# q and k projected a chunk ahead, states one chunk behind, constants in one load, x1 transposed by DMA

## What was changed

The first pass is reordered: in iteration ci TensorE does q and k of ci + 1, V of ci and the state of ci - 1, and ScalarE's order follows. The wk load is two DMAs in place of four, and seven loads of constants (two of them weights of the router) become one of 128 x 58, laid out on the host. The x1 transposes leave TensorE and ScalarE; 16 DMA transposes on the SyncE queue take them over, four before the load of residual rows 8, and four in each of three blocks once the last h group of the block is computed. The stores are issued between them. The numbers of the groups in the feed-forward part (`g_h`, `g_r`) and the order list lose the transposes.

```diff
         def _(eng):
-            for j in range(4):
-                eng.dma_start(wstage[0][:, 512 * j:512 * (j + 1)],
-                              d["wk"][:, 512 * j:512 * (j + 1)]).then_inc(s["wk%d" % j], 16)
-            for off, nm, n in ((C_GB, "gamma", 16), (C_GB + 16, "beta", 16), (C_M, "cmask", 1), (C_BP2, "bp2", 8)):
-                eng.dma_start(CF[:, off:off + n], d[nm].broadcast_to([128, n])).then_inc(s["cst"], 16)
-            for off, nm, n in ((C_XL, "xl", 8), (C_WP2, "wp2", 8), (C_BP1, "bp1", 1)):
-                eng.dma_start(CF[:, off:off + n], d[nm]).then_inc(s["cst"], 16)
+            for j in range(2):
+                eng.dma_start(wstage[0][:, 1024 * j:1024 * (j + 1)],
+                              d["wk"][:, 1024 * j:1024 * (j + 1)]).then_inc(s["wk%d" % j], 16)
+
+            eng.dma_start(CF[:, C_GB:C_GB + 58], d["cst"]).then_inc(s["cst"], 16)
 
...
+            def transposes(sc):
+
+                for tc in range(4):
+                    eng.dma_start_transpose(x1t3[:, :, 128 * tc:128 * (tc + 1)],
+                                            vx[4 * sc + tc][:, 0:1024]).then_inc(s["xt"], 16)
+
...
+                if i == 8:
+
+                    eng.wait_ge(s["t_ps"], T_AT["rt", 1] + 1)
+                    transposes(0)
                 eng.dma_start(xr[i % 3], d["xres"][128 * i:128 * (i + 1), :]).then_inc(s["xr%d" % (i % 3)], 16)
-            for i in range(NO):
+
+            def store(i):
                 eng.wait_ge(s["y"], i + 1)
                 eng.dma_start(out_h[128 * i:128 * (i + 1), :],
                               YO[:, 1024 * (i % 2):1024 * (i % 2 + 1)]).then_inc(s["st%d" % (i % 2)], 16)
+
+            for sc in range(4):
+                if sc < 3:
+
+                    eng.wait_ge(s["x1"], 4 * sc + 8)
+                    eng.wait_ge(s["g_ps"], g_h(sc, 15) + 1)
+                    transposes(sc + 1)
+                for i in range(4 * sc - 1 if sc > 0 else 0, 4 * sc + 3 if sc < 3 else NO):
+                    store(i)
             eng.wait_ge(s["st0"], 8 * 16)
...
                 n = q_n(ci)
+                eng.wait_ge(xsem[ci % NX], 16 * (ci // NX + 1))
+                if ci == NO:
+                    eng.wait_ge(s["wqc"], 4)
...
-            def project(ci):
+            def v_proj(ci):
                 x = xt[ci % NX]
-                eng.wait_ge(xsem[ci % NX], 16 * (ci // NX + 1))
-                if ci == NO:
-                    eng.wait_ge(s["wqc"], 4)
-                qk(ci)
                 for w in range(2):
...
+
             begin()
+            qk(2)
+            state(0)
             for ci in range(2, 2 * NO):
-                project(ci)
+                if ci != LAST and ci + 1 < 2 * NO:
+                    qk(ci + 1)
                 if ci == LAST:
 
                     eng.wait_ge(s["cr"], LAST)
...
                         ins = eng.matmul(qkb[(LAST + 1) % 2][0:1, 0:256], rtb[:, k:k + 1], wqk3[:, k, 0:256],
                                          start=(k == 0), stop=(k == 7))
                     ins.then_inc(s["qk_ps"], 1)
-                state(ci - 2)
+                v_proj(ci)
+                if ci == LAST:
+                    qk(ci + 1)
+                if ci < 2 * NO - 1:
+                    state(ci - 1)
...
             for sc in range(4):
-                if sc > 0:
-                    eng.wait_ge(s["g"], g_x1T(sc - 1, 3) + 1)
+                eng.wait_ge(s["xt"], 64 * (sc + 1))
                 for ft in range(16):
                     g = guse(g_h(sc, ft))
                     for k in range(8):
                         ins = eng.matmul(g, W1E[:, 2048 * k + 128 * ft:2048 * k + 128 * (ft + 1)], x1t3[:, k, :],
                                          start=(k == 0), stop=(k == 7))
                     ins.then_inc(s["g_ps"], 1)
-                if sc < 3:
-                    for tc in range(4):
-                        g = guse(g_x1T(sc, tc))
-                        x1T(g.bitcast(BF16), 4 * sc + 4 + tc).then_inc(s["g_ps"], 1)
                 if sc == 0:
                     eng.wait_ge(s["w2"], 16 * 16)
                 for dt in range(8):
...
-            for ci in range(2 * NO):
-                project(ci)
+            square(0)
+            root(0)
+            square(1)
+            v_out(0)
+            root(1)
+            v_out(1)
+            square(2)
+            root(2)
+            for ci in range(2, 2 * NO):
...
+                elif ci + 1 < 2 * NO:
+                    square(ci + 1)
+                v_out(ci)
+                if ci == LAST:
+                    square(ci + 1)
+                if ci + 1 < 2 * NO:
+                    root(ci + 1)
+                if NO <= ci < 2 * NO - 1:
+                    prefix(ci - NO)
...
-                if i >= 12:
-                    x1T(tuse("x1T", i - 12).bitcast(BF16), i - 12).then_inc(s["t"], 1)
...
-                if sc < 3:
-                    for tc in range(4):
-                        x1T(gwait(g_x1T(sc, tc)).bitcast(BF16), tc).then_inc(s["g"], 1)
```

More of the change, by code:

```diff
@@ L29 @@
 HEAD = [POS.index(p) for p in range(H)]
-C_SC, C_ME, C_MO, C_M, C_OMM, C_EPS, C_EPS4 = 0, 1, 2, 3, 4, 5, 6
-C_M8, C_GB, C_XL, C_WP2, C_BP1, C_BP2, C_B1, C_B2 = 8, 268, 300, 308, 316, 317, 325, 341
-C_E8, C_ONE, C_N = 349, 357, 485
+C_SC, C_ME, C_MO, C_OMM, C_EPS, C_EPS4 = 0, 1, 2, 4, 5, 6
+C_M8, C_GB, C_XL, C_WP2, C_BP1, C_BP2, C_M, C_B1, C_B2 = 8, 268, 300, 308, 316, 317, 325, 326, 342
+C_E8, C_ONE, C_N = 350, 358, 486
 T_ORDER = [("kq", 0), ("qfT", 0), ("qfT", 1), ("rt", 0)]
@@ L45 @@
     T_ORDER += [("rt", {1: 3, 2: 5}[_i])] if _i in (1, 2) else []
-    T_ORDER += [("x1T", _i - 12)] if _i >= 12 else []
 T_AT = {u: n for n, u in enumerate(T_ORDER)}
@@ L73, in g_h @@
 def g_h(st, ft):
-    return 28 * st + ft
-def g_x1T(st, tc):
-    return 28 * st + 16 + tc
+    return 24 * st + ft
 def g_r(st, dt):
-    return 28 * st + (20 if st < 3 else 16) + dt
+    return 24 * st + 16 + dt
 SEMS = ("iota setup cst wo wo2_0 wo2_1 qf_last one wkc wqc qk_ps v_ps st_ps sq var std cr v kf pre pre8 stot "
         "sfree qf8 eo eoz xlb t_ps t s_ps s p_ps p qf mask var1 std1 rstd1 x1 wp rt1 rt2 rt3 rt4 rt5 idx bias "
-        "w2 g_ps g bo xb var2 std2 rstd2 y st0 st1 m0 wk0 wk1 wk2 wk3 wq0 wq1 wq2 wq3 wv0 wv1 wv2 wv3 "
-        "x0 x1b x2 x3 x4 x5 xr0 xr1 xr2 w1").split()
+        "w2 g_ps g bo xb var2 std2 rstd2 y st0 st1 m0 wk0 wk1 wq0 wq1 wq2 wq3 wv0 wv1 wv2 wv3 "
+        "x0 x1b x2 x3 x4 x5 xr0 xr1 xr2 w1 xt").split()
 def build_nc():
@@ L95, in build_nc @@
     for name, shape in [
[L96 to L99, removed]
+        ("xo", [NO, 128, 1024]), ("xw", [NO, 128, 1024]), ("xres", [T // 2, D]), ("cst", [128, 58]),
+        ("wq", [128, 2048]), ("wk", [128, 2048]), ("wv", [128, 8192]), ("wo", [128, 8192]),
+        ("wp1", [128, 1024]),
         ("W1", [E * 1024, F]), ("W2", [E * F, D]), ("b1", [E * 128, 16]), ("b2", [E * 128, 8]),
@@ L189, in build_nc @@
         gb = sb + tb
+        x1t3 = X1T[:].rearrange("p (k t) -> p k t", t=512)
         xsem = [s[n] for n in ("x0", "x1b", "x2", "x3", "x4", "x5")]
@@ L509, in wo @@
                     ins.then_inc(s["p_ps"], 1)
[L511 to L516, removed]
             def router(n):
@@ L620, in _ @@
                     router(2 * i + 1)
-                if i >= 12:
-                    x1T(tuse("x1T", i - 12).bitcast(BF16), i - 12).then_inc(s["t_ps"], 1)
             wo(NO - 1, 0)
             wo(NO - 1, 1)
-            x1t3 = X1T[:].rearrange("p (k t) -> p k t", t=512)
             def guse(n):
@@ L675, in _, with square @@
         def _(eng):
-            def project(ci):
+            def square(ci):
                 c0 = 256 if ci < NO else 0
@@ L682, in project, with root, v_out @@
                 eng.activation(sqb[:, c0:512], qkb[n % 2][:, c0:512], AF.Square).then_inc(s["sq"], 1)
+            def root(ci):
+                c0 = 256 if ci < NO else 0
+                eng.wait_ge(s["var"], q_n(ci) + 1)
+                eng.activation(tmp[:, c0 // 16:32], st[:, 32 + c0 // 16:64], AF.Sqrt, bias=CF[:, C_EPS:C_EPS + 1],
+                               scale=1.0 / 16).then_inc(s["std"], 1)
+            def v_out(ci):
                 for w in range(2):
@@ L690, in project @@
                              vb[n % 3].rearrange("p (h c) -> p h c", c=64)).then_inc(s["v"], 1)
-                eng.wait_ge(s["var"], q_n(ci) + 1)
-                eng.activation(tmp[:, c0 // 16:32], st[:, 32 + c0 // 16:64], AF.Sqrt, bias=CF[:, C_EPS:C_EPS + 1],
-                               scale=1.0 / 16).then_inc(s["std"], 1)
             def prefix(j):
@@ L717, in _ @@
                     eng.activation(sql, qkb[(LAST + 1) % 2][0:1, 0:256], AF.Square).then_inc(s["sq"], 1)
-                if ci > NO:
-                    prefix(ci - NO - 1)
-                if ci == LAST:
                     eng.wait_ge(s["var"], LAST + 2)
@@ L757, in oT @@
                 eng.copy(OT[i % 2], t).then_inc(s["t"], 1)
-            def x1T(t, tc):
```

(20 more changed lines are left out.)

## What the kernel has to compute

```python
q = (x @ Wq.T).reshape(B, T, 16, 16); k = (x @ Wk.T).reshape(B, T, 16, 16); v = (x @ Wv.T).reshape(B, T, 16, 64)
def feature_map(x):                       # layernorm over the 16, then all 256 products
    xn = (x - mean(x)) * rsqrt(var(x) + 1e-5) * gamma + beta
    return (xn[..., :, None] * xn[..., None, :]).reshape(..., 256) * 16 ** -0.5
qf, kf = feature_map(q), feature_map(k)
o = causal_linear_attention(qf, kf, v)    # state += kf.T @ v; o = tril(qf kf.T) v + qf state
o = o / (sum_k qf * cumsum(kf) + 1e-10)
x1 = layernorm(x + o @ Wo.T)
sel = argmax(softmax(gelu(x1[:, -1] @ Wp1 + bp1) @ Wp2 + bp2))      # one expert for each sequence
h = gelu(x1 @ W1[sel] + b1[sel])
out = layernorm(x1 + 0.3 * ((h @ W2[sel] + b2[sel]) @ Wo2 + bo))
```

## Baseline

| | us |
|---|---|
| median of 3 runs | 702.02 |
| profiled execution, its own time | 701.57 |
| its span on the slowest core (core 7) | 699.9 |
| spans of the eight cores | 680.9 to 699.9 |
| TensorE busy, of the span | 621.9 (89%) |
| VectorE / ScalarE / GpSimd busy | 342.0 / 320.6 / 147.0 |

### One profiled run, no edit

One profiled execution on the slowest core, in us unless ns is written; L12 is line 12 of the kernel. 1 busy time (PEld: TensorE's weight loads), 2 busy tenths in 40 slices (PEclk: granted clock), 3 DMA queues, 4 the chain that ended last, 5 costly groups with the idle time before them and its releaser, 6 DMA issues.

```text
span 699.9 us, 12866 instructions; the slowest of 8 cores (680.9 to 699.9 us)
## 1 busy us (share of the span) xinstructions
PE 621.9 (89%) x4411; PEld 320.5 (46%) x4411; DVE 342.0 (49%) x772; ACT 320.6 (46%) x490; POOL 147.0 (21%) x203
## 2 busy tenths in 40 slices
PE   0899999999987987888888799998999899989993
PEld 0356554454545554445445345443544354434441
DVE  4286886988897566667765410062005300350026
ACT  0233335555565484767766464225423451343123
POOL 4001111222123243454555100021002200130011
PEclk9999999999995898999999999999999999999997
DMA  8963693322012011895665900010001100020002
GB/s 140 159 110 48 90 135 47 46 34 44 1 43 79 2 31 32 149 179 114 135 113 109 172 1 1 1 60 31 1 0 61 61 0 1 31 91 1 1 30 120
DMA packets 16254, 43.85 MB, mean 63 GB/s; under 512 B 2736, under 2 KB 2752, under 8 KB 15808
## 3 DMA queue, kind: packets, MB, share of 16 engines
q0 software_dynamic: 9136, 23.09, 22.3%
q1 hardware_dynamic: 7056, 19.96, 9.0%
HBM read 57.71 MB, written 8.39 MB: 94 GB/s over the span
## 4 chain that ended last, share of the span: by engine, by line
PE 63%; ACT 9%; DVE 8%; issue 6%; DMA 5%; DVEq 5%; another core or an unknown queue 3%; POOL 1%; ACTq 0%; SPq 0%; POOLq 0%
PE p L658 16%; PE p L390 13%; PE p L644 12%; PE p L354 5%; PE p L670 3%; DMA wproj<-wv 3%; ACT qfT L741 3%; PE p L506 2%; DVEq L1180 2%; PE p L405 2%; DMA xr<-xres 2%; ACT att L751 2%; PE p L458 1%; PE p L488 1%
## 5 line engine op out<-in xcount | busy, mean ns | idle before, releaser
L644 PE MATMUL p<-x1T,wproj 128*128 128x512 bf16 x512 | 113.5, 383 | 6.7 <-ACT wo_h L844 6.7
L658 PE MATMUL p<-wo_h,pre 128*128 128x512 bf16 x512 | 111.2, 379 | 0.5 <-issue 0.5
L390 PE MATMUL p<-wproj 128*128 128x512 bf16 x480 | 108.5, 379 | 0.0
L306 POOL TENSOR_TENSOR feat<-vx,wproj 128x1024 f32<-128x1024 bf16 x16 | 34.2, 2146 | 269.6 <-DVE st L1186 269.6
L1161 DVE RECIPROCAL st<-st 128x1 f32<-128x1 f32 x16 | 2.6, 164 | 168.4 <-ACT st L862 168.4
L644 PEld LDWEIGHTS p<-x1T,wproj 128*128 128x128 bf16 x512 | 50.2, 99 | 69.3 <-issue 10.9
L658 PEld LDWEIGHTS p<-wo_h,pre 128*128 128x128 bf16 x512 | 50.0, 98 | 60.5 <-issue 0.9
L390 PEld LDWEIGHTS p<-wproj 128*128 128x128 bf16 x480 | 47.0, 98 | 53.6
L689 ACT CAST vx<-p 128x512 bf16<-128x512 f32 x64 | 37.5, 589 | 68.2 <-PE p L390 65.9
L844 ACT ACTIVATE wo_h<-p,cf 128x512 bf16<-128x512 f32 x64 | 42.6, 688 | 46.8 <-PE p L644 46.7
L249 POOL TENSOR_SCALAR_AFFINE_SELECT att<-att 128x512 bf16<-128x512 bf16 x64 | 42.9, 692 | 93.2 <-ACT att L751 92.9
(11 more groups left out here) (185 smaller groups left out, 817.9 us busy)
## 6 DMA issues: line engine op xcount, KB each, us to landing
xr<-xres SPq DMA_DIRECT2D x16, 512.0 KB
out<-qfT SPq DMA_DIRECT2D x16, 512.0 KB, 2.6
wproj<-xo POOLq DMA_DIRECT2D x16, 256.0 KB, 7.7
wproj<-xw POOLq DMA_DIRECT2D x16, 256.0 KB, 3.8
wproj<-wv POOLq DMA_DIRECT2D x4, 512.0 KB, 18.8
wo_h<-wo POOLq DMA_DIRECT2D x1, 2048.0 KB, 19.6
xn<-wo POOLq DMA_DIRECT2D x2, 1024.0 KB, 16.6
pre<-wk SPq DMA_DIRECT2D x4, 256.0 KB, 4.2
```

Source lines behind the costliest of these rows:

```text
L390: ins = eng.matmul(vb[n % 3], x[:, 128 * k:128 * (k + 1)], wv3[:, k, 512 * w:512 * (w + 1)], start=(k == 0), stop=(k == 7))
L644: ins = eng.matmul(g, W1E[:, 2048 * k + 128 * ft:2048 * k + 128 * (ft + 1)], x1t3[:, k, :], start=(k == 0), stop=(k == 7))
L658: ins = eng.matmul(g, W2E[:, 1024 * f + 128 * dt:1024 * f + 128 * (dt + 1)], HSB[:, 512 * f:512 * (f + 1)], start=(f == 0), stop=(f == 15))
```

## On the chip

Faster: a run takes 0.78% less time than it did.

The change made the kernel faster by about 5.5 us: 697.84 us against 703.25 us (medians of 20 runs each), a ratio of 0.9922 with a 95% interval of 0.9893 to 0.9952. The forecast was 691 us with a range of 685 to 699; the time is in the range, and the gain is half of the 11.2 us that was summed up. When the same kernel was run once more, beside one of its variants, the ratio was 0.9839 (0.9781 to 0.9897), so the size of the gain is less sure than either interval says. A ratio leaves out runs in which one die ran at a lower clock; so it can differ from that of the medians.

A forecast was written before the change was run, and what follows sets the result against it. TensorE was taken to bound the kernel where the change acts. Terms 5.4 + 1.8 + 4 + 1 - 1 = 11.2 us took 702.0 to about 691 us, with a range from 685 to 699.

The forecast's parts named there:

- Feed-forward part: Between first and second product of three of four blocks: 32 TensorE transposes of 1.79 us each leave the chain, 5.4 us.
- The twelve DMA transposes under the later products: In the feed-forward part: the 27.8 + 13.8 us of the two later products should cover them, so no charge.
- Start: Beside the V weights load that bounds the start: seven constant loads of tiny packets become one, 1 us gained.
- End of the first pass: TensorE stops of 1.26, 2.71 and 1.21 us: VectorE starts the last chunk about a chunk sooner, 4 us gained.
- Attention part: Four groups of eight transposes leave TensorE, 1.8 us gained; four DMA transposes before one residual load cost 1 us.
- The strongest other way: DMA transposes over 10 us each outlast each block's later products and delay the residual load: about 716 us; slower, chance 0.08.

## Review

### Why the prediction was half right

The forecast was a gain of 11.2 us; the kernel gained 5.5 (703.25 to 697.84 us, medians). The direction held, and so did the mechanism of the largest term, the transposes taken off TensorE in the feed-forward part. Two other terms gained next to nothing or lost, which outweighed two that were sized too small, and the slowest core gained less than the mean of its die. That the time fell inside the range of 685 to 699 us was owed to the width of the range.

**Feed-forward part: right, a little low.** The forecast took three groups of 32 TensorE transposes at 1.79 us off the chain, 5.4 us. The part became 6.2 us shorter (303.3 to 297.1 us, mean of the slower die). This is the main cause of the measured gain: with the new first pass kept and all transposes put back on TensorE, the part took 304.4 us and the kernel was only 0.3% under the one before (ratio 0.9971), against 0.8% with the full change (1.6% in a repeat). The twelve DMA transposes under the later products were covered, as forecast: TensorE goes from h to r and from block to block without a wait for them.

**Start: right, low.** Forecast 1 us for seven small loads made one; the projections of `begin` ended 2.3 us sooner (31.1 to 28.8 us). The wk load in two pieces in place of four came with it, and the two were not tried apart.

**End of the first pass: the step that failed.** The forecast counted 4 of 5.2 us of TensorE stops as gone, since VectorE would start the last chunk sooner with q and k projected a chunk ahead. The pass itself became 0.4 us shorter. The two stops at its end shrank from 3.97 to 0.34 us on the slowest core, but the stop at about 137 us, where the last token's q is projected ahead of its turn, grew from 1.21 to 2.61 us, and behind it seven of eight cores ran 3.4 us at 1.2 GHz, which slows the matmuls by 1.7 us. On the mean of the slower die the stops of the pass fell from 5.6 to 3.8 us, and the slowed matmuls took most of that back. Part of the gain at the end was only TensorE coming there late: on the one core without the lower clock the stop there was 1.61 us.

The forecast followed the new order on TensorE, ScalarE and VectorE and left out GpSimd. GpSimd's multiplies of the running states now fell on bf16 instructions of VectorE and stretched eight of them on each core, 5.9 to 6.8 us in all, about 2.7 us of it ahead of the last token. With those multiplies moved behind GpSimd's last load, the stop at the last token and the lower clock behind it were gone on all cores, and the pass was 3.2 us shorter than with the full change on the slower die and 1.7 us on the faster one. On four cores, where the moved multiplies did little harm, it took 175.5 or 175.6 us, 4.2 us less than the 179.7 of the kernel before: the 4 us of the forecast were there. On the other four the moved multiplies held one VectorE instruction for 5.80 us in place of 0.69, and TensorE stopped 3.11 us at the end of the pass in place of 0.91 to 1.03.

The Trainium skill, page "SBUF — State Buffer", section "SBUF: two separate sides", says that VectorE and GpSimd share one pair of ports to SBUF, which VectorE needs in some modes and when both its inputs are in SBUF, and that whichever starts first holds it for its whole instruction while the other blocks. The trace agrees in kind: a 0.41 us add takes up to 1.43 us beside a load issue of 0.59 us and a multiply of 0.70 us. Beside load issues alone none of 268 VectorE instructions grew, and beside multiplies alone one grew to 5.80 us; so it is the multiply that blocks.

**Attention part: failed too.** The forecast took off 1.8 us for 32 transposes gone from TensorE and put on 1 us for the four DMA transposes in front of a residual load, 0.8 us shorter in all. It became 0.8 us longer on the slower die and 2.5 us on the faster one. Neither side of the term held. The stretch that holds TensorE's transposes, from the residual of chunk 11 to the first matmul of the feed-forward part, was on the mean only 0.5 us (slower die) and 0.7 us (faster die) shorter in the five profiles without them than in the three with them, so the 1.8 us were not there to gain. And four DMA transposes in a row hold SyncE's queue for 5.7 to 10.8 us, so that residual load 8 lands late: VectorE sat idle for 1.1 to 4.6 us before it on the eight cores, 1.28 us on the slowest, where it had been 0.36 us. With the transposes issued one by one behind four loads, the wait is gone on every core and the attention part is 3.7 us shorter on the faster die, but 1.3 us longer on the slower one, which sets the time. So on the slower die the hold-up is not shown to be what made the part longer; the cause of its 0.8 us stays open.

The Trainium skill, page "Advanced Engine Details and Errata", section "X-Bar Transpose (TRN2)", says that DMA transposes are as fast as plain ones. Here they were not, and the measurement decides: in the feed-forward part 256 KB landed 3.1 to 4.7 us after issue (median 3.3 or 3.4), a plain store of 512 KB after 2.6 us in the median. The queue shows it too: a transpose holds SyncE's queue for 1.22 to 2.10 us there (median 1.31) and for up to 5.69 us beside weight loads, a plain 512 KB load for 0.33 us in the median.

**What the sum left out.** These terms add to 8.0 us on the mean core of the slower die, which is the stages' difference. The slowest core, whose time counts, gained 4.1 us in the profiles and 5.5 us in the 20 runs; the four cores of its die lie further apart in the attention part than before (161.4 to 169.3 us, before 162.4 to 164.7). Why is not settled. Nor is the size: a repeat gave 1.6% in place of 0.8%.

**The strongest other way** was that DMA transposes would take over 10 us each and hold up each block. They held the queue for 1.3 us each there (median) and landed within 5 us. In the attention part the slowest landed 9.5 us after its issue.

A part of the two failed terms can be won back: with the multiplies late and the transposes spread, the kernel ran at 691.38 us beside 695.23 us for the full change. On the slower die 3.2 us of this is the shorter first pass; whether the spread transposes add anything there is not shown.

### What to carry to other kernels

When an order is changed on one engine, work out what the engines that are not in the diff do at the same instants: GpSimd arithmetic that used to wait can fall on VectorE's bf16 instructions and stretch them. Moving it elsewhere in one long row can hold a single VectorE instruction as long as the row lasts. In a queue that issues in order, count how long each kind of DMA holds the queue, not only how fast its bytes move, and put loads that something waits for ahead of bulk work that nothing waits for yet. A stop that is removed at the end of a stage is only a gain if the engine that caused it has the slack; look for the next place where it will be late.

### What the runs showed of the hardware

- A GpSimd multiply of 128x260 bf16 (0.69 us) with a load issue before it stretches a VectorE bf16 add of 128x256 beside it from 0.41 us to 1.1 to 1.4 us. The load issue alone does not: 268 VectorE instructions beside one kept their length to 0.01 us. Ten such multiplies in a row (6.43 us) held one VectorE instruction of 0.69 us for 5.80 us.
- A DMA transpose of 128x1024 bf16 from SBUF to SBUF holds SyncE's queue for 1.22 to 2.10 us in the feed-forward part (median 1.31) and for 1.28 to 5.69 us beside weight loads.
- A stop of TensorE of 2.15 us, with one of 0.46 us shortly before it, was followed by 3.4 us at the lower clock on seven of eight cores and by none on the eighth; the stop of 1.21 us in the kernel before was not followed by any.
- In each of the eight profiles the four cores of one die, and hardly those of the other, show TensorE's semaphores 1 to 3 us after the modelled end of the matmul, in place of 0.15 us, while the expert weights are loaded (up to 5.6 us in the profile of the repeated full change), and need about 10.4 us for an attention chunk where the others need 8.6. Which die it is went with the chip and not with the kernel where several kernels ran on one chip. The attention part is 9 to 16 us longer on that die, and the cause was not looked for.
